# A fused attention and mixture-of-experts kernel: scoring and sending the first batch element inside attention's last group of heads

## The chip, the cores and the metric

The kernel runs on one core of a Trainium2 chip. The metric is device time in microseconds (us) of one execution, lower is better. TensorE is PE in the profile (PEld its weight loads), VectorE is DVE, ScalarE is ACT, GpSimd is POOL, SyncE is SP.

## The reference

The input x is 4 batch elements x 1024 rows x 128 columns in f32. The block is computed in three parts: half a step of an "ffn" block, a block with linear attention and an MLP, and half a step of the same "ffn" block again.

```python
x = x + 0.5 * ffn(layernorm(x))
x = x + attn(layernorm(x))      # elu(q)+1, elu(k)+1, sums over heads, then an MLP with gelu
x = x + 0.5 * ffn(layernorm(x))

def ffn(x):
    q, k, v = x @ w_qkv, 16 heads of 8
    o = softmax(causal(q @ k.T / sqrt(8))) @ v @ w_o
    h = layernorm(x + o, g1, b1)
    probs = softmax(h @ wg)                 # 8 experts
    top 2 experts for each row, weights renormalised
    moe = sum of w * (gelu(h @ w1[e] + bb1[e]) @ w2[e] + bb2[e])
    return layernorm(h + moe, g2, b2)
```

## The kernel before

The program is `ffn("f1")` and then `ffn("f2")`. Each is a block `attention`, then a block `experts`; `f1` is preceded by a first layernorm. The linear attention with its MLP has no block of its own: it is computed inside the experts of `f1` (`linear = tag == "f1"`), so those steps hold more work. Between blocks all engines meet.

**Attention** goes through 16 groups (4 batch elements x 4 groups of 4 heads). All engines walk one list, `SCHEDULE`, built by `schedule()` from the hand-written order `STEP` of 72 places. Item kinds: `S` scores for the row maxima (PE, reduced by DVE), `MT` maxima turned and subtracted from q (PE, DVE), `ST` transposed scores (PE) and their exponential (ACT), on the diagonal followed by a mask that POOL applies (L818), `PV` the product with the values (PE), `CP` and `OT` the sums copied and turned back, `NO` the division, by DVE (L740) and POOL (L823), which completes `o` of one batch element. `NO` of batch element 0 is complete after group 3 of 16, that of element 3 at the very end. `S` runs one group ahead, so in the last group only `ST`, `PV`, `CP`, `OT` are left and DVE has little to do. PE results for DVE go through two units of two PSUM banks; results for ACT through three banks in turn; an item waits until its unit or bank is emptied. The last group is the pass n = 15 of the loop over `STEP`.

**The front** of the experts prepares one group of rows (8 tiles of 128 rows, that is one batch element; a quad `m` is 4 tiles, two quads make a group): turn `o` (PE, ACT), multiply by w_o (PE), add to xn and take moments (DVE L1262, `row_moments`), square root (ACT L400, `deviations`), normalise (DVE, `normalise_rows`), turn again (PE, ACT L1242), router product (PE L1158), softmax exponent (ACT), `choose` the top two (DVE), `rank` (PE), `place_rows` (DVE L470 to L510, the place of each row is written at L502 and L503). Beside it POOL scales and shifts the rows (`shift_rows`), and then `send` scatters them to memory by expert: 16 indirect DMAs per group (L439, two per tile).

**The experts** then work on 23 blocks of 128 rows a group. For each block SP loads the expert's weights (L1029, 578 KB) and the rows (L1018), PE turns the rows, multiplies by w1 (`up`, L1066), ACT applies gelu (L1185), PE multiplies by w2 (`down`, L1076), DVE adds the bias (L1317, `results`), ACT stores. SP has six weight buffers and loads six blocks ahead, but loads of weights behind the first rows of a group wait in the same queue for `sent` of that group. The loop is over steps `n` and nine places `k` in each; every engine goes through `n`, `k` in the same order:

```python
FRONT_STEP = [-2, -1, 2, 4]      # the step n in which the front of group 0, 1, 2, 3 is done
STEPS = range(FRONT_STEP[0], QUAD + (C if linear else A))    # QUAD = 8, A = 2, C = 4
```

Group g's blocks lie in steps 2g and 2g+1. In the experts of `f1` they fill 13 of the 18 places, in those of `f2` all 18. So steps -2 and -1 hold only the fronts of groups 0 and 1; the blocks start in step 0. The sends of a group are issued by POOL one step after its front. Lag A = 2: in step n quad m = n - 2 is gathered back by eight indirect DMAs (POOL L1430), combined (DVE L1280) and normalised. In `f1` lag BB = 3 is the linear attention (POOL outer products L1445, PE sums over heads L1113 as `kv0` and `kv1` at places 1 and 2, DVE `attend` L1292 to L1303 for tiles 0, 1 at place 1 and tiles 2, 3 at place 2) and lag C = 4 the MLP.

In a place PE does its blocks' items but the last `down`, then the other stages, then that last `down`; DVE likewise takes the last `results` of a place at its end. A `down` waits until the result two blocks before has been taken.

Of the kernel before, what the change touches and what calls it, by code (L numbers as in the profile page):

```python
# [23 lines left out]
AX = mybir.AxisListType  # L24
# [84 lines left out]
BANKS_OF = {"ST": 2, "P": 1, "V": 1}  # L109
UNIT_KINDS = ("S", "MT", "OT")  # L110
# [3 lines left out]
def schedule():  # L114
# [6 lines left out]
    for n in range(GROUPS + 1):  # L121
# [3 lines left out]
        for d, kind, x, y in STEP:  # L125
# [28 lines left out]
EXP_BANK = {(it.n, it.x): it.eu for it in SCHEDULE if it.kind == "ST" and it.y == 1}  # L154
VALUES_BANK = {(it.n, it.x): it.eu for it in SCHEDULE if it.kind == "V"}
# [4 lines left out]
def program(nc, q_x, ln1_w, ln1_b, wq, bq, wk, bk, wv, bv, wo, bo, ln2_w, ln2_b, fc_w, fc_b, proj_w, proj_b,  # L160
            w_qkv, w_o, g1, b1, wg, w1, bb1, w2, bb2, g2, b2, consts, out):
    with ExitStack() as ctx:
# [163 lines left out]
        def normalise(dve, par, out_tile, in_tile):  # L326
# [3 lines left out]
            for t in range(4):  # L330
# [32 lines left out]
                                   "centred"), QUAD)  # L363
        each_group = dict.fromkeys(("chosen", "ranked", "placed", "ex_ready"), GROUPS_OF)
        each_group.update(unranked=GROUPS_OF)
# [173 lines left out]
        def attention_of(tag, mine):  # L539
# [68 lines left out]
            with nc.Block() as block:  # L608
                @block.tensor
                def _(pe):  # L610
                    for it in SCHEDULE:
# [57 lines left out]
                        elif it.kind == "PV":  # L669
# [13 lines left out]
                            last.then_inc(pv_done, 1)  # L683

                @block.scalar
                def _(act):
                    act.wait_ge(ones, 1)
                    for it in SCHEDULE:
# [29 lines left out]
                        elif it.kind == "OT":  # L718
                            b, g = divmod(n, NG)
                            act.wait_ge(unit_full, it.du + 1)  # L720
                            if b and (g, it.x) == (0, 0):
# [5 lines left out]
                                                 ACT.Copy).then_inc(unit_done[it.du % 2], 1)  # L727

                @block.vector
                def _(dve):  # L730
# [5 lines left out]
                    for it in SCHEDULE:  # L736
                        if it.kind == "NO":
                            b = it.n // NG
                            emptied(dve, SUMS_UNIT[it.n, 1])
                            nc.vector.reciprocal(rs[:, :, :], sums[:, :, :, HD]).then_inc(inverse, 1)  # L740
                        n = it.n
# [28 lines left out]
                        elif it.kind == "MT":  # L770
                            if it.x == 0 and n >= 2:
# [4 lines left out]
                                                    ALU.subtract).then_inc(unit_done[it.du % 2], 1)  # L776

# [26 lines left out]
                def _(pool):  # L804
                    nc.gpsimd.memset(va[:, :, :, HD:VW1], 1.0).then_inc(ones, 1)
                    for it in SCHEDULE:
# [13 lines left out]
                        elif it.kind == "NO":  # L820
# [5 lines left out]
                                ALU.mult).then_inc(normed, 1)  # L826

# [76 lines left out]
        def experts(tag, own, sem):  # L904
# [11 lines left out]
            FRONT_STEP = [-2, -1, 2, 4]  # L916
# [5 lines left out]
            STEPS = range(FRONT_STEP[0], QUAD + (C if linear else A))  # L922
# [66 lines left out]
            for n in STEPS:  # L989
                for k in range(LAST):  # L990
# [9 lines left out]
                    for use, place_ in (("turn_f", 1), ("prod_f", 2), ("turn_zf", 4), ("logits", 5)):  # L1000
                        if place_ == k:
                            ring += [(use, q) for q in front_at(n)]
                    if k == 7 and group_at(n) is not None:
                        ring.append(("ranks", group_at(n)))
# [4 lines left out]
            with nc.Block() as block:  # L1009
# [26 lines left out]
                def _(pe):  # L1036
# [43 lines left out]
                    for n in STEPS:  # L1080
                        for k in range(LAST):
# [58 lines left out]
                            for m in front_at(n):  # L1140
                                q = m % QUADS_OF
                                if k == 1:
                                    turned("turn_f", m, four(o, m)).then_inc(s["turned_f"], 1)
                                if k == 2:
                                    done(pe, "otf_ready", m)
                                    at = bank_of("prod_f", m)
# [4 lines left out]
                                if k == 4:  # L1151
                                    done(pe, "norm4", m)
                                    turned("turn_zf", m, four(o, m)).then_inc(s["turned_zf"], 1)
                                if k == 5:
                                    done(pe, "htf_ready", m)
                                    at = bank_of("logits", m)
# [4 lines left out]
                            if k == 7 and group_at(n) is not None:  # L1161
                                done(pe, "chosen", group_at(n))
                                rank(bank_of("ranks", group_at(n)) * BANK).then_inc(s["ranked"], 1)
# [345 lines left out]
```

## Time and profile before

| | us |
|---|---|
| median of 3 runs | 2183.38 |
| lowest, highest | 2180.88, 2193.83 |
| the profiled execution, span | 2185.9 |
| the profiled execution, its own time | 2187.69 |
| mean granted TensorE clock in it | 0.851 |
| PE busy | 1668.3 (76%) |
| DVE busy | 1394.4 (64%) |
| ACT busy | 1189.0 (54%) |
| POOL busy | 690.4 (32%) |

The span is the first to the last instruction; the execution's own time is 1.8 us longer. Busy shares are averages over stages with different limits. The granted clock 1.00 is 2.4 GHz, 0.50 is 1.2 GHz; a row between the two means that part of its stretch ran at either level. In the rows below `x8` counts merged instructions, and the bracket at the end is the idle time of that engine just before, with what ended it.

### The profile page before, as it was taken

To read this page: it belongs to the slowest core of one execution; us is meant where nothing else is said; L and a number is where in the kernel's file an instruction comes from. 1 tells how busy PE (TensorE), PEld (TensorE's weight loads), DVE (VectorE), ACT (ScalarE), POOL (GpSimd) and SP (SyncE) were. 2 spreads that over 40 slices of the span, in tenths; PEclk is the share of its full clock that TensorE was granted. 3 is DMA by queue.
4 is the path that set the end of the run, shared out by engine and by line. 5 is a ranking of instruction groups with operands and counts; after the bars stand their busy time and mean duration, and the time that the engine had idled before them with its cause. 6 is when DMAs were issued, how large, how long until landed. Compare 5 with 4: busy or idle time off the path is not lost. (4 is left out here: it accounts for less than half of the span.)

```text
span 2185.9 us, 37423 instructions
## 1 busy us (share of the span) xinstructions
PE 1668.3 (76%) x11682; PEld 1023.6 (47%) x11682; DVE 1394.4 (64%) x4516; ACT 1189.0 (54%) x2877; POOL 690.4 (32%) x930
## 2 busy tenths in 40 slices
PE   3478999999858666769766449999999984976680
PEld 1223333433348665658545223333343334966680
DVE  5557888889251466776697457787788925353342
ACT  2156787877525535646532217777677762554350
POOL 1012232322262343543343012222232226244623
PEclk9579999999759778989888658898899986987895
DMA  3382212120039542636100021212202002975681
GB/s 81 58 196 40 41 24 46 18 43 1 1 100 326 165 160 79 200 93 207 42 10 1 10 43 26 43 27 31 39 16 45 1 1 100 351 228 193 226 286 33
DMA packets 132062, 198.36 MB, mean 91 GB/s; under 512 B 21106, under 2 KB 95900, under 8 KB 131868
## 3 DMA queue, kind: packets, MB, share of 16 engines
q1 hardware_dynamic: 91736, 164.35, 27.2%
q0 software_dynamic: 8192, 16.79, 2.5%
q10 hardware_dynamic: 31940, 14.85, 2.4%
q8 instruction: 95, 1.56, 0.3%
q14 instruction: 99, 0.81, 0.1%
HBM read 137.96 MB, written 33.31 MB: 78 GB/s over the span
## 5 line engine op out<-in xcount | busy, mean ns | idle before, releaser
L713 ACT ACTIVATE f_pt<-ps 128x512 f32<-128x512 f32 (+3 forms) x1536 | 658.9, 501 | 304.5 <-PE ps L666 296.3
L757 DVE CUSTOM_DVE_ANT_0 f_junk<-ps,sb_mask 128x256 bf16<-128x256 f32 (+3 forms) x1024 | 451.1, 486 | 136.8 <-PE ps L637 133.5
L666 PE MATMUL ps<-f_qt,f_ka 32*128 32x512 f32 (+3 forms) x1536 | 452.2, 457 | 34.0 <-ACT f_pt L713 31.6
L637 PE MATMUL ps<-f_ka,f_qs 32*128 32x512 f32 (+3 forms) x1536 | 354.2, 469 | 70.9 <-DMA f_ka<-f_raw 39.5
L680 PE MATMUL ps<-f_pt,f_va 128*9 128x512 f32 (+3 forms) x3072 | 349.7, 530 | 0.1
L763 DVE TENSOR_REDUCE f_partial<-ps 128x2 f32<-128x1024 f32 x256 | 309.5, 1219 | 30.6 <-PE ps L637 28.7
L666 PEld LDWEIGHTS ps<-f_qt,f_ka 32*128 32x128 f32 x1536 | 209.4, 192 | 232.8 <-ACT f_pt L713 196.1
L1185 ACT ACTIVATE f_experts_h<-ps,f_experts_wb 128x128 f32<-128x128 f32 x736 | 210.2, 375 | 188.3 <-PE ps L1066 179.5
L637 PEld LDWEIGHTS ps<-f_ka,f_qs 32*128 32x128 f32 x1536 | 153.5, 197 | 310.3 <-DVE f_partial L763 80.6
L816 POOL TENSOR_TENSOR sb_gate<-sb_cst 128x1 f32<-128x1 f32 x256 | 49.4, 193 | 680.1 <-ACT f_pt L713 680.1
L1076 PE MATMUL ps<-f_experts_wb,f_experts_h 128*128 128x128 f32 x1472 | 212.4, 291 | 29.3 <-ACT f_experts_h L1185 15.2
L1066 PE MATMUL ps<-f_experts_xbt,f_experts_wb 128*128 128x128 f32 x1472 | 218.8, 297 | 8.9 <-DMA f_experts_wb<-weights 8.7
L1076 PEld LDWEIGHTS ps<-f_experts_wb,f_experts_h 128*128 128x128 f32 x1472 | 194.5, 205 | 36.1 <-ACT f_experts_h L1185 17.8
L1066 PEld LDWEIGHTS ps<-f_experts_xbt,f_experts_wb 128*128 128x128 f32 x1472 | 200.0, 211 | 14.2 <-DMA f_experts_wb<-weights 13.3
L1430 POOL DMA_INDIRECT f_experts_yab<-rows_out,sb_place x128 | 126.8, 990 | 187.2 <-DMA rows_out<-f_experts_yb 151.3
L818 POOL TENSOR_SCALAR_AFFINE_SELECT f_pt<-f_pt 128x512 f32<-128x512 f32 x256 | 162.4, 635 | 34.1 <-issue 0.2
L439 POOL DMA_INDIRECT rows_in<-sb_o,sb_place x128 | 125.0, 977 | 59.5 <-issue 35.7
L1058 PE MATMUL ps<-sb_cst,f_experts_xb 128*128 128x128 f32 x184 | 57.0, 310 | 111.3 <-ACT f_experts_xbt L1173 61.9
L1317 DVE TENSOR_TENSOR f_experts_yb<-ps,f_experts_wb 128x128 f32<-128x128 f32 x184 | 51.4, 289 | 138.9 <-PE ps L1076 106.5
L400 ACT ACTIVATE sb_sds<-sb_ves 128x4 f32<-128x4 f32 x64 | 12.3, 203 | 177.1 <-DVE sb_ves L396 177.0
L1113 PE MATMUL ps<-f_experts_pr,sb_cst 128*128 128x144 f32 x512 | 80.7, 326 | 23.5 <-POOL f_experts_pr L1445 23.5
L1113 PEld LDWEIGHTS ps<-f_experts_pr,sb_cst 128*128 128x128 f32 x512 | 79.8, 227 | 34.8 <-issue 33.8
(170 smaller groups left out, 2050.1 us busy)
## 6 DMA issues: line engine op xcount, KB each, us to landing
f_experts_wb<-weights SPq DMA_DIRECT2D x184, 578.0 KB, 5.4
f_experts_xb<-rows_in SPq DMA_DIRECT2D x184, 64.0 KB, 5.1
rows_out<-f_experts_yb ACTq DMA_DIRECT2D x184, 64.0 KB
f_qs<-f_hi SPq DMA_DIRECT2D x256, 32.0 KB
f_ka<-f_hi SPq DMA_DIRECT2D x256, 32.0 KB
rows_in<-sb_mask SPq DMA_DIRECT2D x4, 1472.0 KB
f_xt<-sb_ft SPq DMA_DIRECT2D x8, 512.0 KB, 2.9
f_qs<-f_raw SPq DMA_DIRECT2D x128, 32.0 KB
```

Source lines behind the costliest of these rows:

```text
L637: last = nc.tensor.matmul(ps[:, c0:c0 + kk1 - kk0], qs[strip(h), g, i * P:(i + 1) * P], ka[strip(h), g, kk0:kk1], start=True, stop=True)
L666: nc.tensor.matmul(bank(bank_at(it, a), width), ka[strip(h), g, j * P:(j + 1) * P], qt[strip(h), n % 2, c0:c0 + width], start=True, stop=T ...
L680: last = nc.tensor.matmul(ps[STRIP * h:STRIP * h + VW1, col:col + width], va[:, j, g * G4 + h, :], pt[:, slot(n, (half, j)), h, 0:width], ...
L713: nc.scalar.activation(pt[:, slot(n, it.x), head_of(it, a), 0:width], bank(bank_at(it, a), width), ACT.Exp, scale=SCALE).then_inc(bank_don ...
L757: last = nc.vector.tensor_tensor_reduce(junk[:, it.du % 2, a, 0:width], ps[:, at + a * BANK:at + a * BANK + width], mask[:, BANK - width:B ...
L763: nc.vector.tensor_reduce(partial[:, i - 4, x, 2 * it.y:2 * it.y + 2], both, AX.X, ALU.max).then_inc(unit_done[it.du % 2], 1)
L818: nc.gpsimd.affine_select(out=corner, in_=corner, compare_op=ALU.is_ge, fill=0.0, base=0, pattern=[[0, G4], [1, P]], channel_multiplier=-1 ...
L1066: last = nc.tensor.matmul(ps[:, col:col + ROWS], wb[:, b % W_PLACES, c * P:(c + 1) * P], xbt[:, b % T_PLACES, :], start=True, stop=True)
L1076: last = nc.tensor.matmul(ps[:, col:col + P], h1[:, b % 2, c, j * P:(j + 1) * P], wb[:, b % W_PLACES, w_at:w_at + D], start=c == 0, stop=c ...
L1113: last = nc.tensor.matmul(ps[:, at:at + 2 * HD * VW].rearrange("p (t n) -> p t n", t=2), ident, pr1[:, 2 * i:2 * i + 2, h, :, :].rearrange ...
L1185: last = nc.scalar.activation(h1[:, b % 2, c, :], ps[:, col:col + ROWS], ACT.Gelu_apprx_tanh, bias=wb[:, at, BB1_AT + c:BB1_AT + c + 1])
L1430: nc.gpsimd.indirect_dma_start(yab[:, m % 2, t, i, :], None, rows_out[g][:, :], bass.IndirectOffsetOnAxis(ap=place[:, 4 * m + t, i:i + 1], ...
```

## The change

The front of group 0 (batch element 0) moves from step -2 of the experts into the last group of attention, as new items of `SCHEDULE` with their own kinds: `FT` turn, `FP` product with w_o and moments, `FS` square roots, `FN` normalise, `FZ` turn, `FH` scale and shift on POOL, `FL` router product, `FE` exponent, `FC` choose, `FR` rank and place, `FD` the sends of one tile each, at places 43, 46, ... 64. They use attention's units and banks. The front of group 1 moves from step -1 to step 0, beside the first blocks of group 0, so its sends move from step 0 to step 1. Steps -2 and -1 are gone. `attend` goes from places 1 and 2 to places 2 and 3 of each step, and there ahead of the front and of the MLP's DVE work; the PE sums it reads stay where they were. Wherever a count was kept per quad or group of the front in the experts, it starts one group later.

```diff
+BANKS_OF = {"ST": 2, "P": 1, "V": 1, "FT": 1, "FZ": 1}
+UNIT_KINDS = ("S", "MT", "OT", "FP", "FL", "FR")
+LAST_STEP = GROUPS - 1
+FRONT = [
+    (LAST_STEP, 2, "FT", 0), (LAST_STEP, 4, "FT", 1), (LAST_STEP, 8, "FP", 0), (LAST_STEP, 15, "FS", 0), (LAST_STEP, 18, "FN", 0),
+    (LAST_STEP, 22, "FZ", 0), (LAST_STEP, 23, "FZ", 1), (LAST_STEP, 24, "FH", 0), (LAST_STEP, 24, "FH", 1),
+    (LAST_STEP, 29, "FL", 0), (LAST_STEP, 30, "FE", 0), (LAST_STEP, 32, "FC", 0), (LAST_STEP, 38, "FR", 0),
+    *((LAST_STEP, 43 + 3 * t, "FD", t) for t in range(8)),
+]
...
+        for place_, (d, kind, x, y) in enumerate(STEP):
+            order += [(0, front_kind, i, 0) for step_, at, front_kind, i in FRONT if (step_, at) == (n, place_)]
...
+                        elif it.kind == "FP":                                                  # PE
+                            pe.wait_ge(bank_done, FRONT_BANK["FT", 1] + 1)
...
+                        elif it.kind == "FR":
+                            done(pe, "chosen", n)
+                            rank(unit_at(it)).then_inc(unit_full, 1)
...
+                        elif it.kind == "FS":                                                  # ACT
+                            for m in range(QUADS_OF):
+                                deviations(act, m, 4)
...
+                        elif it.kind == "FE":
+                            emptied(act, FRONT_UNIT["FL"])
+                            nc.scalar.activation(ex[:, :, :], ex[:, :, :], ACT.Exp).then_inc(s["ex_ready"], 1)
...
+                        if it.kind == "FN":                                                    # DVE
+                            for m in range(QUADS_OF):
+                                normalise_rows(dve, m)
+                        if it.kind == "FC":
+                            choose(dve, 0)
...
+                        elif it.kind == "FD":                                                  # POOL
+                            if it.x == 0:
+                                pool.wait_ge(s_fill, 16 * FILLS)
+                            send(pool, 0, it.x)
...
-            FRONT_STEP = [-2, -1, 2, 4]
+            FRONT_STEP = [None, 0, 2, 4]
...
-            STEPS = range(FRONT_STEP[0], QUAD + (C if linear else A))
+            STEPS = range(QUAD + (C if linear else A))
...
+                            if linear:
+                                for m in quads_at(n, BB):
+                                    if k in (2, 3):
+                                        for t in (2 * k - 4, 2 * k - 3):
+                                            attend(m, t)
                             for m in front_at(n):
                                 front(m, k)
...
-                                for m in quads_at(n, BB):
-                                    if k in (1, 2):
-                                        for t in (2 * k - 2, 2 * k - 1):
-                                            attend(m, t)
```

## Rows read from the trace of the kernel before

**Rows 1.** Stretches: length, busy time by engine, granted clock, DMA share, GB/s.

```profile
596.00:644.00 48.00, 23.46 (x115) 20.89 (x115) 30.02 (x164) 12.21 (x19) 24.49 (x25) 0.57 0.12 39
...
1760.00:1798.00 38.00, 31.40 (x196) 11.29 (x194) 3.37 (x10) 23.34 (x59) 9.41 (x19) 0.85 0.00 1
1798.00:1848.00 50.00, 23.19 (x115) 20.56 (x115) 31.31 (x168) 13.25 (x19) 26.23 (x25) 0.57 0.14 43
1848.00:1897.00 49.00, 46.94 (x385) 45.31 (x386) 12.89 (x46) 26.30 (x92) 15.05 (x16) 0.96 1.01 365
```

**Rows 2.** Timeline, attention of f2 to the first block: start, length, engine, line.

```profile
1798.09 1.94 PE L323 MATMUL ps<-sb_cst,sb_o 128*128 128x128 f32 x8 [3.71 <-PEq L608]
...
1800.68 1.28 ACT L400 ACT_TABLE_LOAD   x1
...
1806.68 0.21 ACT L400 ACTIVATE sb_sds<-sb_ves 128x4 f32<-128x4 f32 x1 [2.05 <-DVE sb_ves L396]
...
1821.43 0.16 DVE L503 SCALAR_TENSOR_TENSOR sb_place<-sb_both,sb_first 128x8 uint32<-128x8 f32 x1
1821.88 1.05 POOL L439 DMA_INDIRECT rows_in<-sb_o,sb_place  x1 [7.52 <-DVE sb_place L503]
...
1841.11 1.04 POOL L439 DMA_INDIRECT rows_in<-sb_o,sb_place  x1 [0.30 <-issue]
...
1843.44 1.96 SPq L1018 DMA_DIRECT2D f_experts_xb<-rows_in  x4
...
1848.72 1.51 PE L1066 MATMUL ps<-f_experts_xbt,f_experts_wb 128*128 128x128 f32 x6
```

**Rows 3.** Timeline, the same passage in f1.

```profile
596.38 1.94 PE L323 MATMUL ps<-sb_cst,sb_o 128*128 128x128 f32 x8 [3.71 <-PEq L608]
...
619.63 0.16 DVE L503 SCALAR_TENSOR_TENSOR sb_place<-sb_both,sb_first 128x8 uint32<-128x8 f32 x1
...
644.42 1.93 PE L1066 MATMUL ps<-f_experts_xbt,f_experts_wb 128*128 128x128 f32 x8
```

**Rows 4.** Timeline, DVE and POOL in the last group of f2.

```profile
1760.49 0.69 DVE L775 TENSOR_TENSOR f_qt<-f_qs,ps 128x512 fp32r<-128x512 f32 x1 [0.45 <-PE ps L649]
...
1791.77 0.63 POOL L818 TENSOR_SCALAR_AFFINE_SELECT f_pt<-f_pt 128x512 f32<-128x512 f32 x1
1795.78 1.96 POOL L823 TENSOR_TENSOR sb_o<-f_sums,f_rs 128x1024 f32<-128x1024 f32 x1 [3.38 <-DVE f_rs L740]
```

**Rows 5.** Timeline of f2: blocks at both ends of step 2; combines in steps 2, 3, 6, 7.

```profile
1898.79 1.13 PE L1066 MATMUL ps<-f_experts_xbt,f_experts_wb 128*128 128x128 f32 x8
...
1921.09 1.14 DVE L1280 SCALAR_TENSOR_TENSOR f_experts_acc<-f_experts_yab,sb_part,sb_o 128x128 f32<-128x128 f32 x4 [3.83 <-DMA f_experts_yab<-rows_out,sb_place]
...
1944.56 1.16 PE L1066 MATMUL ps<-f_experts_xbt,f_experts_wb 128*128 128x128 f32 x8 [0.34 <-DMA f_experts_wb<-weights]
...
1957.54 1.14 DVE L1280 SCALAR_TENSOR_TENSOR f_experts_acc<-f_experts_yab,sb_part,sb_o 128x128 f32<-128x128 f32 x4
...
2089.92 1.14 DVE L1280 SCALAR_TENSOR_TENSOR f_experts_acc<-f_experts_yab,sb_part,sb_o 128x128 f32<-128x128 f32 x4
...
2116.44 1.14 DVE L1280 SCALAR_TENSOR_TENSOR f_experts_acc<-f_experts_yab,sb_part,sb_o 128x128 f32<-128x128 f32 x4
```

**Rows 6.** Timeline of f1: first gather of group 0 and first combine.

```profile
704.17 0.98 POOL L1430 DMA_INDIRECT f_experts_yab<-rows_out,sb_place  x1 [38.64 <-DMA rows_out<-f_experts_yb]
...
715.63 1.14 DVE L1280 SCALAR_TENSOR_TENSOR f_experts_acc<-f_experts_yab,sb_part,sb_o 128x128 f32<-128x128 f32 x4 [15.96 <-DMA f_experts_yab<-rows_out,sb_place]
```

**Rows 7.** Waits of DVE in 700 to 1250 us: total, times, longest.

```profile
DVE f_experts_pr L1292 <- PE ps L1113: 60.2, 9, 10.4
```

**Rows 8.** Timeline, DVE in step 7 of f1: first and last lines of attend.

```profile
1052.44 1.35 DVE L1292 TENSOR_TENSOR f_experts_pr<-f_experts_feat,ps 128x1152 f32<-128x1152 f32 x1 [8.67 <-PE ps L1113]
...
1060.15 0.69 DVE L1350 TENSOR_TENSOR sb_x<-sb_x,f_experts_gs 128x512 f32<-128x512 f32 x1
...
1069.76 0.29 DVE L1303 TENSOR_TENSOR f_experts_os<-f_experts_res,f_experts_den 128x128 f32<-128x128 f32 x1
```

More of the change, by code:

```diff
@@ L776, in _ @@
                                                     ALU.subtract).then_inc(unit_done[it.du % 2], 1)
+                        elif it.kind == "FP":
+                            for q in range(2):
+                                m = 2 * n + q
+                                last = nc.vector.tensor_tensor(four(xn, m), four(xn, m), quad((at // BANK) + q), ALU.add)
+                            last.then_inc(unit_done[it.du % 2], 1)
+                            dve.drain()
+                            for m in (2 * n, 2 * n + 1):
+                                row_moments(dve, m)
+                        elif it.kind == "FL":
+                            logits = ps[:, at:at + TILES_OF * E].rearrange("p (t e) -> p t e", e=E)
+                            nc.vector.tensor_reduce(peak[:, :], logits, AX.X, ALU.max)
+                            dve.drain()
+                            nc.vector.tensor_tensor(ex[:, :, :], logits, each(peak[:, :]), ALU.subtract).then_inc(unit_done[it.du % 2], 1)
+                        elif it.kind == "FR":
+                            place_rows(dve, n, at, unit_done[it.du % 2])
                 @block.sync
@@ L1234, in _ @@
                                 if k == 1:
[L1235 to L1236 removed]
+                                    done(act, "turned_f", m - QUADS_OF)
+                                    nc.scalar.activation(otf[:, q, :], bank(ring_bank("turn_f", m - QUADS_OF)), ACT.Copy).then_inc(s["otf_ready"], 1)
                                 if k == 2:
@@ L1260, in front @@
                         if k == 2:
-                            done(dve, "f_product", m)
-                            nc.vector.tensor_tensor(four(xn, m), four(xn, m), quad(ring_bank("prod_f", m)), ALU.add).then_inc(s["f_summed"], 1)
+                            done(dve, "f_product", m - QUADS_OF)
+                            nc.vector.tensor_tensor(four(xn, m), four(xn, m), quad(ring_bank("prod_f", m - QUADS_OF)), ALU.add).then_inc(s["f_summed"], 1)
                             dve.drain()
@@ L1387, in _ @@
                                 if k == 8:
-                                    done(dve, "ranked", group_at(n))
-                                    place_rows(dve, group_at(n), ring_bank("ranks", group_at(n)) * BANK, s["unranked"])
+                                    done(dve, "ranked", group_at(n) - 1)
+                                    place_rows(dve, group_at(n), ring_bank("ranks", group_at(n) - 1) * BANK, s["unranked"])
                             if linear:
@@ L1418, in _ @@
                         pool.wait_ge(s["ones"], 1)
-                        pool.wait_ge(s_fill, 16 * FILLS)
                     def gather(m):
@@ L1457, in _ @@
                         for m in front_at(n):
-                            done(pool, "turned_zf", m)
+                            done(pool, "turned_zf", m - QUADS_OF)
                             shift_rows(pool, m)
```

73 lines of the change are left out of this document (52 added, 21 removed).

## The prediction

> **What bounds the kernel now.** I read the busy times by stretch first. From 596 to 644 us and from 1798 to 1848 us, between attention and the first expert block of each half, no engine is busy for more than 63% of the time, PE for less than half, and its granted clock is 0.57, so most of its passes run at 1.2 GHz. Right behind, PE is busy for 46.9 of 49 us at 0.96 with the DMA share at 1.01: once blocks flow, PE and the weight loads are both full [rows 1]. So the two passages are chains of latencies, and I follow them in the timeline. In `f2` the first turn of `o` starts at 1798.09, the places of group 0 are written at 1821.43, the sixteen sends start at 1821.88 and the last at 1841.11, SP's row loads follow at 1843.44 and the first `up` starts at 1848.72 [rows 2]. That is 50.6 us: 23.5 of front (1821.6 - 1798.1), about 20 of sends at (1841.11 - 1821.88) / 15 = 1.28 us each, 2.3 until they have landed and 5.3 to the first block. In `f1` the same is 644.42 - 596.38 = 48.0 us [rows 3]. The diff removes both passages, 98.6 us, from between the stages; the question is what it puts in elsewhere.
>
> **Attention's last group.** Its last maxima leave DVE at 1761, POOL's last mask is done at 1792.40, and the division of batch element 3 ends at 1797.74 [rows 4]. In this group DVE is busy for 3.4 of 38 us, POOL for 9.4, ACT for 23.3 [rows 1]. The new items run in that order on every queue, so I lay the chain out:
>
> - `FT` can start at about 1762, behind the first `ST`. The front needs 23.5 us with nothing beside it [rows 2], which gives 1785.5 for the places.
> - Interleaving adds to it. `FS` stops ACT until the moments are there, as ACT's second square root waited 2.05 us here [rows 2]; everything behind it, the exponentials of the group, waits too, then needs its table back (1.28 us, the load in [rows 2]), and some exponentials of the order stand before `FZ` and before `FE`. I count 1.3 for the table, 4 for eight to ten exponentials of about 0.3 to 0.5 us, and 2 for PE at the lower clock: places at 1793. Bounds: 1785.5 with no delay, 1800 with twice that delay.
> - Then POOL. Behind the places stand 16 x 1.28 = 20.5 us of sends, and the masks of the last three diagonal products are queued between them: the one of (1, 5) behind two tiles, that of (1, 6) behind six, that of (1, 7) behind all eight. Three masks with their gates are 3 us. So the last mask ends at 1793 + 23.5 = 1816.5, not at 1792.4, and the last `PV`, `CP`, `OT` and the division wait for it. From mask to experts it is 1798.09 - 1792.40 = 5.7 us [rows 2, 4]. The experts start at 1822.2, 24 later than now.
>
> This is the wait that takes the place of the one removed: the sends are not hidden, they move in front of a mask. What stays behind the start: weights and rows, 5.3 us from the row loads to the first `up` [rows 2]. First block at 1827.5 instead of 1848.7: **21.2 us** gained in `f2`. The `f1` passage is 2.6 shorter and its last group the same list; I take **20 us**. Bounds for each: 14 to 29.
>
> On the table load the trace has a row: 1.28 us, directly behind a copy [rows 2]. The Trainium skill (ScalarE: Activation LUTs, What ACT_TABLE_LOAD costs) puts 1.38 us of drain on top of each switch. By that page two switches per attention would be 2.8 us longer, and the whole sum 5.5 us longer; I stay with the row, as nothing idle stands ahead of that load.
>
> **The front of group 1 in step 0.** In the old step -1 it ran beside the sends of group 0 and cost nothing. In step 0 it shares PE with blocks that keep PE full. Its own PE work is half of 23.2 us at clock 0.57 [rows 1], that is 23.2 / 2 x 0.57 = 6.6 us at full clock: the lower bound, 7. Step 2 has the same front beside 12 blocks: it takes 1944.56 - 1898.79 = 45.8 us, while the 23 blocks of group 0 took 1898.79 - 1848.72 = 50.1 us or 2.18 each, so 12 would take 26: 20 us extra, including the combine and DVE's wait of 3.83 for the gather [rows 2, 5]. From combine to combine it is 36.5 us in step 2 and 26.5 in step 6 without a front [rows 5], so the later half of the front alone costs 10. In step 0 there is no combine, and stalls of PE let the weight loads run up to six blocks ahead. I take **12 us** for each of the two halves, bounds 7 and 19. Named parts: ACT held behind square roots and two pairs of table loads, `choose` and `place_rows` on DVE in front of `results`, PE waiting for `htf`.
>
> **The sends of group 1 in step 1.** They start when step 0 ends and take 20.5, and 2.3 + 5.3 more to the first block of group 1: 28 us, beside 11 blocks x 2.18 = 24 us in `f2`. Weight loads of group 1 stand behind that wait on SP. In `f1` step 1 has seven blocks, and POOL gathers group 0 behind these sends; now that gather waits for stores until 704.17 and the combine is at 715.63 [rows 6]. Placed at the end of step 0, the sends (20.5) are done about when the stores land (7 blocks, 15 us, and some 6 for the last stores). Cost: **1 us** each, bounds 0 and 6. Since the first combine waits for gathers in both halves [rows 5, 6], what the first block gains reaches the rest one to one.
>
> **`attend` one place later.** DVE now waits 60.2 us in nine waits for these sums [rows 7]. In step 7 it waits 8.67 until 1052.44, and `attend` for four tiles ends at 1070.05 with the sum into `x` (1060.15) between the pairs, covering PE's second sums [rows 8]. Later, that work comes first: but the last `results` of place 1 also needs PE behind the same first sums, so DVE's idle time isn't filled. The four tiles end some 3 us later where blocks are many; where DVE waited for the second sums, moments and norm are now done before, some 1.5 us gained; where PE is behind anyway, nothing. **0 us**, bounds -8 and +20 over the eight steps. The bookkeeping by group costs nothing, and the removed wait for `s_fill` was long over.
>
> **Sum.** 21.2 + 20 - 2 x 12 - 2 x 1 - 0 = 15.2 us gained of 2187.69: 2172.5 for such an execution. The profiled one is 4.3 above the median of the runs, so the median becomes 2183.4 - 15.2 = **2168 us**, -0.7%. A difference under 1% is about what a measurement of this kernel can't tell from no change.
>
> **Rivals.**
> 1. *The blocks hide the front.* In step 0 the weight loads are the limit (share 1.01), six buffers absorb PE's stalls, and the front costs 1 or 2 us. For it: no combine, no gather in step 0. Against it: PE is busy 96% there too [rows 1]. Gain 21.2 + 20 - 2 x 2 = 37 to 41: **2144**.
> 2. *`attend` costs: slower.* Mechanism: the last `results` of place 2 and those of place 3 now stand beside 14.6 us of `attend`, 3.65 a tile; PE's `down` waits for them, so weights come free later and the step grows. If each of the eight steps grows by 5.5, that is +44 - 15: **2212**. It decides from (15 + 22) / 8 = 4.6 us a step on. Against it: 60 us of DVE's time are waits [rows 7].
> 3. *The chain in attention slips so far that it frees nothing:* ACT's stop at `FS` and PE's at `FR` wait for each other's queues, places at 1812. Gain 2, less 26 for front and sends, plus part of the stretch that PE then no longer does elsewhere: **2190**.
> 4. *DVE's wait for the sums is filled after all,* 3 us in eight steps: **2144**, the same time as rival 1 by another way.
>
> **Chances.** Forecast 0.5 (its own range 2155 to 2182), rival 1 0.2, rival 2 0.12, rival 3 0.13, rival 4 0.05. Over 1% faster is below 2161.5: rivals 1 and 4 and a quarter of the forecast, 0.37. Over 1% slower is above 2205: rival 2 and a little of rival 3, 0.14. Within 1%: 0.49. The range takes in rivals 1 and 4 and the bounds of the terms, and leaves rival 2 out: 2138 to 2198.
>
> **What the new profile would show.** The places of group 0 written about 32 us after the last maxima; POOL's sends back to back with the masks between them and PE idle before the last `PV`; the experts' first block 5 us after their start; 12 blocks of step 0 taking 38 us in `f2`; DVE's waits for the sums no smaller in total. The forecast fails if the last mask isn't what ends attention, if step 0 takes under 30 or over 45 us, or if the steps of `f1` from 3 to 9 change in length by over 2 us each.

## The result and the profile after

The changed kernel takes **2222.6 us** (median of four runs, 2214.3 to 2228.4); the kernel before took 2187.8 beside it. The ratio is **1.0154, 95% interval 1.0111 to 1.0198**: slower, where I forecast 0.7% faster. Once more on another chip, in twelve runs, it was 1.0080 (1.0043 to 1.0118). So the loss is real and its size is 0.8 to 1.5%, 17 to 35 us. Some executions fall into a slower state; ratios leave them out, medians don't. The profiled execution has a span of 2212.5 us (before 2185.9) at a granted clock of 0.848 (0.851).

I cut both executions at events that each kernel has: DVE's subtraction behind the last but one set of maxima (the prediction's "last maxima"), the first `up` (the first block), and the first and last combine. A combine stands for the start of its step: from one to the next is one step of the experts. These are their rows in the trace of the kernel before that were not yet shown.

```profile
555.20 0.69 DVE L775 TENSOR_TENSOR f_qt<-f_qs,ps 128x512 fp32r<-128x512 f32 x1 [0.45 <-PE ps L649]
...
834.13 3.80 DVE L1280 SCALAR_TENSOR_TENSOR f_experts_acc<-f_experts_yab,sb_part,sb_o 128x128 f32<-128x128 f32 x4 [6.15 <-DMA f_experts_yab<-rows_out,sb_place]
913.57 1.14 DVE L1280 SCALAR_TENSOR_TENSOR f_experts_acc<-f_experts_yab,sb_part,sb_o 128x128 f32<-128x128 f32 x4
...
1136.98 4.98 DVE L1280 SCALAR_TENSOR_TENSOR f_experts_acc<-f_experts_yab,sb_part,sb_o 128x128 f32<-128x128 f32 x3
1304.00 0.69 DVE L775 TENSOR_TENSOR f_qt<-f_qs,ps 128x512 fp32r<-128x512 f32 x1
...
1874.59 1.06 PE L1066 MATMUL ps<-f_experts_xbt,f_experts_wb 128*128 128x128 f32 x8
```

And the same events in the timeline of the changed kernel, whose lines are numbered 13 to 83 higher. They answer to the rows just above and to [rows 3] to [rows 6]; 1892.53 is the first block behind step 0 of `f2`, 1925.23 the first of group 1.

```profile
575.81 0.69 DVE L835 TENSOR_TENSOR f_qt<-f_qs,ps 128x512 fp32r<-128x512 f32 x1 [0.45 <-PE ps L662]
...
650.87 1.93 PE L1149 MATMUL ps<-f_experts_xbt,f_experts_wb 128*128 128x128 f32 x8
...
732.38 1.14 DVE L1363 SCALAR_TENSOR_TENSOR f_experts_acc<-f_experts_yab,sb_part,sb_o 128x128 f32<-128x128 f32 x4 [20.15 <-DMA f_experts_yab<-rows_out,sb_place]
...
849.21 2.94 DVE L1363 SCALAR_TENSOR_TENSOR f_experts_acc<-f_experts_yab,sb_part,sb_o 128x128 f32<-128x128 f32 x1 [3.72 <-DMA f_experts_yab<-rows_out,sb_place]
938.38 1.14 DVE L1363 SCALAR_TENSOR_TENSOR f_experts_acc<-f_experts_yab,sb_part,sb_o 128x128 f32<-128x128 f32 x4
...
1173.26 4.97 DVE L1363 SCALAR_TENSOR_TENSOR f_experts_acc<-f_experts_yab,sb_part,sb_o 128x128 f32<-128x128 f32 x3
1343.04 0.69 DVE L835 TENSOR_TENSOR f_qt<-f_qs,ps 128x512 fp32r<-128x512 f32 x1
...
1892.53 1.06 PE L1149 MATMUL ps<-f_experts_xbt,f_experts_wb 128*128 128x128 f32 x8
...
1925.23 2.07 PE L1149 MATMUL ps<-f_experts_xbt,f_experts_wb 128*128 128x128 f32 x8 [3.56 <-DMA f_experts_wb<-weights]
...
1945.43 1.14 DVE L1363 SCALAR_TENSOR_TENSOR f_experts_acc<-f_experts_yab,sb_part,sb_o 128x128 f32<-128x128 f32 x4
```

The differences make this table, in us. Each column is one profiled execution; "after, again", `attend` back and both last are experiments 5, 1 and 8.

| stretch | before | after | after, again | `attend` back | both last |
|---|---|---|---|---|---|
| start to last maxima of `f1` | 555.2 | 575.8 | 566.5 | 575.5 | 554.6 |
| to first block | 89.2 | 75.1 | 74.9 | 75.1 | 79.4 |
| to first combine | 71.2 | 81.5 | 82.5 | 84.9 | 68.1 |
| to last combine | 421.4 | 440.9 | 441.4 | 420.5 | 420.9 |
| to first maxima of `f2` | 167.0 | 169.8 | 169.6 | 167.6 | 166.6 |
| to last maxima of `f2` | 456.5 | 439.5 | 446.2 | 442.6 | 442.3 |
| to first block | 88.2 | 72.3 | 72.3 | 72.4 | 80.0 |
| to first combine | 72.4 | 90.6 | 87.5 | 87.9 | 70.5 |
| to the end | 264.8 | 267.1 | 265.9 | 262.6 | 262.9 |

The passages, from last maxima to first block, gain 14.1 and 15.9 us, 30.0. From first block to first combine 10.3 and 18.2 go, 28.5. The combines of `f1` stand 19.5 further apart. What is left, 2.8 behind the last combine of `f1`, 2.3 to the end and 20.6 - 17.0 in attention, brings the sum to the 26.6 between the spans. The 20.6 and 17.0 are not the change's: the last section comes back to them.

**The passage of `f2` in the changed kernel** gave 16 and not 21. The timeline of DVE, POOL, PE and SP:

```profile
1782.51 0.69 DVE L835 TENSOR_TENSOR f_qt<-f_qs,ps 128x512 fp32r<-128x512 f32 x1 [0.45 <-PE ps L662]
...
1814.51 0.17 DVE L515 TENSOR_SCALAR sb_place<-sb_first 128x8 uint32<-128x8 f32 x1
...
1815.54 1.06 POOL L452 DMA_INDIRECT rows_in<-sb_o,sb_place  x1 [5.96 <-issue]
...
1831.74 0.97 POOL L452 DMA_INDIRECT rows_in<-sb_o,sb_place  x1 [0.30 <-issue]
1832.73 0.21 POOL L891 TENSOR_TENSOR sb_gate<-sb_cst 128x1 f32<-128x1 f32 x1
1834.44 0.64 POOL L893 TENSOR_SCALAR_AFFINE_SELECT f_pt<-f_pt 128x512 f32<-128x512 f32 x1 [1.50 <-issue]
1835.22 1.04 PE L693 MATMUL ps<-f_pt,f_va 128*9 128x256 f32 x8 [8.08 <-POOL f_pt L893]
1835.23 0.99 POOL L452 DMA_INDIRECT rows_in<-sb_o,sb_place  x1 [0.15 <-issue]
...
1841.60 0.64 POOL L893 TENSOR_SCALAR_AFFINE_SELECT f_pt<-f_pt 128x512 f32<-128x512 f32 x1 [1.32 <-issue]
1842.38 0.62 PE L693 MATMUL ps<-f_pt,f_va 128*9 128x128 f32 x8 [4.42 <-POOL f_pt L893]
...
1849.96 2.05 SPq L1101 DMA_DIRECT2D f_experts_xb<-rows_in  x4
...
1854.82 1.93 PE L1149 MATMUL ps<-f_experts_xbt,f_experts_wb 128*128 128x128 f32 x8
```

To be seen are the sends of group 0, the masks among them, and PE idle for 8.08 and 4.42 us until POOL comes to a mask. The chain is the one that the prediction laid out. A mask between two sends costs 3.49 us (1831.74 to 1835.23) where a send alone takes 1.27, so 2.2 and not 1.

**The sends of group 1 in `f1`**, from the timeline of SP, POOL and PE. SP has loaded weights up to 703.6; the next row load stands behind the last send.

```profile
700.32 3.23 SPq L1112 DMA_DIRECT2D f_experts_wb<-weights  x3
...
710.74 1.16 PE L1159 MATMUL ps<-f_experts_wb,f_experts_h 128*128 128x128 f32 x8 [0.40 <-ACT f_experts_h L1268]
...
716.56 0.96 POOL L452 DMA_INDIRECT rows_in<-sb_o,sb_place  x1 [0.30 <-issue]
...
718.80 1.78 SPq L1101 DMA_DIRECT2D f_experts_xb<-rows_in  x4
...
720.76 0.47 PE L1141 MATMUL ps<-sb_cst,f_experts_xb 128*128 128x128 f32 x1 [8.86 <-DMA f_experts_xb<-rows_in]
```

**The waits around the sums over heads.** First DVE of the kernel before in 700 to 1250 us (beside [rows 7]), then PE of the changed kernel in step 4, 849.2 to 938.4, and in steps 6 to 8, 1001.9 to 1173.3. Columns: total, times, longest.

```profile
DVE f_experts_yb L1317 <- PE ps L1076: 23.3, 13, 5.2
```

```profile
PE ps L1175 <- DVE f_experts_pr L1375: 5.5, 1, 5.5
...
PE ps L336 <- DVE f_experts_os L1386: 12.1, 2, 6.3
```

In the same steps before, the first wait was not there; the second, in 975.5 to 1137.0, was this:

```profile
PE ps L323 <- DVE f_experts_os L1303: 4.3, 1, 4.3
```

DVE in 725 to 1290 us of the changed kernel:

```profile
DVE f_experts_yb L1400 <- PE ps L1159: 82.2, 26, 10.3
...
DVE f_experts_pr L1375 <- PE ps L1196: 11.6, 1, 11.6
```

DVE's 60.2 us of waiting for the sums are down to 11.6, but its waits for PE's `down` grew from 23.3 to 82.2. Together they are 93.8 us where they were 83.5: nothing was filled. With `attend` later, DVE comes to the result of a block first, and most of the same idle time is booked there. With `attend` alone moved (experiment 2) the two rows are 11.0 and 81.2, with it put back (experiment 1) 57.5 and 23.4.

### The profile page after: what moved, and what is told of

Same layout as the page of the kernel before. It is cut to its first block and busy times, and to the rows that moved or that the text cites. A ratio compares the mean times of both kernels' runs of the same rounds, so it can differ in the third digit from the quotient of the medians.

```text
span 2212.5 us, 37420 instructions
## 1 busy us (share of the span) xinstructions
PE 1669.0 (75%) x11682; PEld 1023.2 (46%) x11682; DVE 1383.7 (63%) x4512; ACT 1193.5 (54%) x2881; POOL 693.4 (31%) x930
## 5 line engine op out<-in xcount | busy, mean ns | idle before, releaser
L1159 PE MATMUL ps<-f_experts_wb,f_experts_h 128*128 128x128 f32 x1472 | 213.0, 292 | 26.0 <-ACT f_experts_h L1268 19.2
L693 PEld LDWEIGHTS ps<-f_pt,f_va 128*9 128x9 f32 x3072 | 46.4, 89 | 114.3 <-issue 60.5
```

The source lines that it names most:

```text
L693: last = nc.tensor.matmul(ps[STRIP * h:STRIP * h + VW1, col:col + width], va[:, j, g * G4 + h, :], pt[:, slot(n, (half, j)), h, 0:width], ...
L1159: last = nc.tensor.matmul(ps[:, col:col + P], h1[:, b % 2, c, j * P:(j + 1) * P], wb[:, b % W_PLACES, w_at:w_at + D], start=c == 0, stop=c ...
```

## Experiments

**1. `attend` put back.** L1465 to L1469 are taken out of the changed kernel and the four old lines stand behind the sums into `x` again. So both parts of this move are undone, the place and the order within it. Two lines of each:

```
-    if k in (2, 3):
-        for t in (2 * k - 4, 2 * k - 3):
+    if k in (1, 2):
+        for t in (2 * k - 2, 2 * k - 1):
```

> The changed kernel with `attend` put back at places 1 and 2, behind the sums into `x`; everything else of the change stays. Theory A (the later `attend` costs): the combines of `f1` go from 732.38 to 1173.26 us in the changed kernel, 440.9 us, against 421.4 before, so the seven steps shrink by about 19 us, and the time falls by about 20 from 2222.6 to about 2203. Rival (the later `attend` is free, and the steps grow for another reason, as the granted clock or the front): the combines stay 440 us apart and the time within 5 us of 2222.6.

Ratio to before 1.0002 (0.9957 to 1.0047), 2187.4 us. First to last combine 420.5 us, step 4 79.7. Theory A is borne out in the stretches, by 20.4 us. The time fell by 35 and not 20 from the first 2222.6; from the 2207.4 of experiment 5 it is 20. Without the late `attend` nothing is gained or lost that shows, within 0.5%.

**2. `attend` alone moved**, in the kernel before, with the same two lines and the place ahead of the front.

> The kernel before with nothing changed but `attend`, at places 2 and 3 and ahead of the front. Theory A: about 20 us slower than before, 2208 us, the growth in the steps of `f1` from the second combine on, most of it in the step of the front of group 3 (79.4 us from combine to combine before, 89.2 after). Rival (free by itself, dear only beside the other parts): 2188 us, and the same 421 us from the first to the last combine.

Ratio 1.0066 (1.0021 to 1.0112), 2204.8 us; 437.0 us between the combines where it was 421.4, step 4 89.2 where it was 79.4. The cost belongs to this part by itself: 16 to 20 us, about half of it in one step.

**3. The front of group 1 ahead of the first block.**

```
-FRONT_STEP = [None, 0, 2, 4]
+FRONT_STEP = [None, -1, 2, 4]
...
-STEPS = range(QUAD + (C if linear else A))
+STEPS = range(-1, QUAD + (C if linear else A))
```

> The changed kernel with the front of group 1 back in a step of its own ahead of the first block, its sends then in step 0. Each half pays a front with nothing beside it, about 20 us (23.5 in the row of before, a little less as nothing is sent in front of it). Theory B (front in step 0 and sends in step 1 cost 20 in `f2`, 37.7 us for 12 blocks where it was 25.9 and 32.7 for the other 11 where it was 24.2; and 16 in `f1`): these come back, and the time stays about equal, 2222 to 2228. Rival, the price of the prediction (13 each half): 2236. Rival (the blocks hide the front, and something else makes them slow): 2255.

2198.8 us, ratio 1.0057 (1.0030 to 1.0083), with the late `attend` in it. That is 23 us under theory B, which started from 2222.6, and 8.6 under the 2207.4 of experiment 5. First block at 89.4 and 91.5 us behind the last maxima, first combine 68.8 and 71.3 behind that: 158.2 and 162.8 together, against 156.6 and 162.9 in the changed kernel, 160.4 and 160.6 before. Wherever this front is put, in a step of its own or beside the blocks, the first combine comes at the same time. But two things move together here, the front and its sends. In a step of its own the front costs 14.3 and 19.2 us (89.4 and 91.5 against 75.1 and 72.3), beside the blocks 13.2 and 8.5 (experiment 10). So in `f2` the blocks do hide part of it, and the later sends cost about as much.

**4. The front of group 0 one group earlier in attention.**

```
-LAST_STEP = GROUPS - 1
+LAST_STEP = GROUPS - 2
```

> The changed kernel with one constant changed: the front of group 0 and its sends stand in attention's group 14 of 16 and not in the last one. Theory C (what ends attention in the changed kernel is POOL's queue of sends ahead of its masks, and the front itself is cheap beside other work): the last group is as long as before, the first block comes 38 + 5 us after the last maxima and not 72, so 28 gained each half, and the front costs about 10 in a full stage: 2222.6 - 36 = about 2187. Rival (in a stage where PE is busy for 95% of the time each stop of ACT and each send ahead of a mask costs in full, over 23 us): 2212 or more.

2237.3 us, ratio 1.0233 (1.0183 to 1.0283): the rival. The first block comes 57.6 and 60.9 us behind the last maxima, 17.5 and 11.4 sooner. But the group in which the front now stands takes 54.2 us in `f1` where 27.2 is the rule, and 54.8 in `f2`. The maxima of `f1`, and busy times by stretch with the granted clock ahead of the DMA share:

```profile
530.11 0.69 DVE L835 TENSOR_TENSOR f_qt<-f_qs,ps 128x512 fp32r<-128x512 f32 x1 [0.44 <-PE ps L662]
...
557.32 0.69 DVE L835 TENSOR_TENSOR f_qt<-f_qs,ps 128x512 fp32r<-128x512 f32 x1 [0.45 <-PE ps L662]
...
611.52 0.69 DVE L835 TENSOR_TENSOR f_qt<-f_qs,ps 128x512 fp32r<-128x512 f32 x1 [0.46 <-PE ps L662]
```

```profile
550.00:562.00 12.00, 11.74 (x95) 4.44 (x95) 10.19 (x30) 8.79 (x21) 2.60 (x7) 1.00 0.01 1
562.00:574.00 12.00, 7.91 (x60) 3.98 (x53) 9.54 (x43) 6.32 (x13) 1.18 (x3) 0.82 0.00 1
574.00:586.00 12.00, 11.90 (x57) 6.63 (x55) 6.92 (x18) 4.94 (x12) 6.67 (x8) 0.50 0.00 0
```

PE idles for 4.09 us of the second stretch, the clock falls in it, and in the third PE is busy for 11.90 of 12 at 1.2 GHz: part of what the front stops is paid again at half clock.

**5. The changed kernel again**, beside the kernels of experiments 6 to 8.

> The changed kernel once more, unaltered, on the same chip as the three beside it, to have its size without a change of chip: its own part, `attend` (19 us less in `f1` when put back), explains 19 of the 33 us that it was slower. If the passages gained and the front and sends lost add up to nothing, as with `attend` put back (ratio 1.0002), it should stand 16 to 20 us over before, ratio 1.008; if 1.015 comes again, 15 us more are lost where the parts meet.

2207.4 us, ratio 1.0080: what `attend` alone explains. The first four runs were some 15 us longer at a granted clock of 0.836 to 0.848; here the ten behind the ratio have 0.844 to 0.854, and what makes the clock differ is open. The two columns of the changed kernel agree within 3.2 us in every stretch but those of attention (9.3 and 6.7).

**6. `attend` late only in steps without a front.**

```
-if k in (2, 3):
-    for t in (2 * k - 4, 2 * k - 3):
+late = 0 if n in FRONT_STEP else 1
+if k in (1 + late, 2 + late):
+    for t in (2 * (k - late) - 2, 2 * (k - late) - 1):
```

> The changed kernel with `attend` one place late in the steps without a front only; in step 4 (and 2, where there is none to do) it is at places 1 and 2 again. Theory D (in a step with a front the bank of kv0 stands in front of the third product of the MLP in the ring, so PE, in order, waits 5.5 us for the late sums and everything behind it shifts): step 4 goes back from 89.2 to about 80 us between its combines, steps 6 to 8 stay 2 to 5 us longer each than before, `f1` from first block to attention 692 to 682. Rival (DVE's time as such, the same in every step): step 4 loses no more than the others, 2 to 3 us.

2194.9 us, ratio 1.0026 (0.9979 to 1.0073). First to last combine 432.0, step 4 83.5. PE's wait of 5.5 at L1175 is gone. Theory D holds for 5.7 of the 9.8 us of step 4; in its place stands a wait of 10.5 for ACT's copy of a block's rows, 5.3 with `attend` back. In this kernel `attend` is at its old places in step 4 but still ahead of the front and of the sums into `x`; whether the 3.8 us above the 79.7 of experiment 1 come from that order, no run shows. Steps 6 and 7 keep 65.4 and 56.3 us (61.4 and 53.3 with `attend` back), with `attend` late in both.

**7. Masks ahead of the sends**, `attend` back. The sends of the first two tiles stay where they are, the other twelve go behind the last mask.

```
-*((LAST_STEP, 43 + 3 * t, "FD", t) for t in range(8)),
+*((LAST_STEP, 43 + 3 * t if t < 2 else 71, "FD", t) for t in range(8)),
```

> The changed kernel with `attend` put back, and in the last group the sends of tiles 2 to 7 behind the last mask and not between the masks. Theory E (POOL's queue as a whole bounds attention's end: sixteen sends, three masks, the division; each change from send to mask costs about 2 us more than the send): two changes less and the last products beside the sends, the time from last maxima to first block goes from 72.4 to about 68 us in `f2`, 75 to 71 in `f1`; the time 2180, as 4 us each are gained. Rival (the masks behind the sends are what costs, and without them attention ends at 38 us again): first block at 50 to 55 us, 2150.

First block at 70.3 and 70.5 us behind the last maxima, 4.8 and 1.8 less; ratio 0.9994 (0.9954 to 1.0034), so theory E as to the passage, and nothing that shows in the time. Most of what the sends cost stays when the masks are done ahead of twelve of them: the division of the last batch element is POOL's too, and in `f2` it starts 0.03 us behind the last send.

**8. Both fronts in attention's last group**, `attend` back. Items of the front carry their group; those of group 1 are put behind group 0's and beside its sends, POOL shifts its rows at the start of the experts and sends them in step 0.

```
+FRONT += [(LAST_STEP, at, kind, i, 1) for at, kind, i in (
+    (34, "FT", 0), (35, "FT", 1), (39, "FP", 0), (60, "FS", 0), (61, "FN", 0), (66, "FZ", 0), (66, "FZ", 1),
+    (70, "FL", 0), (71, "FE", 0), (71, "FC", 0))] + [(GROUPS, 0, "FR", 0, 1)]
...
-FRONT_STEP = [None, 0, 2, 4]
+FRONT_STEP = [None, -1, 2, 4]
...
+for m in range(QUADS_OF, 2 * QUADS_OF):
+    shift_rows(pool, m)
```

> The changed kernel with `attend` put back, and the front of group 1 in attention's last group too, behind that of group 0 and beside its sends, where PE waits 8.1 and 4.4 us for masks; its rows are shifted by POOL and sent in step 0. Theory F (what the change gains in the passage it pays back in steps 0 and 1, because a front and sixteen sends that were hidden before are hidden no more: last maxima to first combine is 160.4 and 160.6 us before and 156.6 and 162.9 after): with both hidden, the first block stays at 72 to 76 us and the first combine comes 70 to 72 behind it, 15 us less in each half: 2187 - 30 = 2157. Rival (first combine is bound by something else, as POOL's sends and gathers in a row, or the chain in attention grows by what step 0 loses): 2180 to 2195.

2149.1 us, ratio **0.9855** (0.9793 to 0.9916). The rows of the last maxima, the first block and the first combine of `f1`:

```profile
554.64 0.69 DVE L837 TENSOR_TENSOR f_qt<-f_qs,ps 128x512 fp32r<-128x512 f32 x1 [0.46 <-PE ps L664]
...
634.07 1.93 PE L1151 MATMUL ps<-f_experts_xbt,f_experts_wb 128*128 128x128 f32 x8
...
702.22 1.14 DVE L1365 SCALAR_TENSOR_TENSOR f_experts_acc<-f_experts_yab,sb_part,sb_o 128x128 f32<-128x128 f32 x4 [17.63 <-DMA f_experts_yab<-rows_out,sb_place]
```

147.6 us from maxima to combine, and 150.5 in `f2`, where it was 160.4 and 160.6 before, 160.0 and 160.3 with `attend` back. The second front makes attention's end 4.3 and 7.6 us later and takes 16.8 and 17.4 out of the way to the first combine. Theory F, with 12.4 and 9.8 us less where it had 15 each. The ratio says more than the stretches do: maxima to combine is 22.9 us shorter than before in both halves together, 1.0%, and attention was at the short end of its spread in this profile.

**9. The sends of group 1 one step later**, a first try, on top of experiment 8.

```
-sending = group_at(n - 1)
+sending = 1 if n == 1 else group_at(n - 1) if n > 1 else None
```

> The kernel with both fronts in the last group (both_last, 2149 us, ratio 0.9855), with one thing changed: the sixteen sends of group 1 wait on POOL for step 1, as in the changed kernel, and don't run in step 0. It prices them alone. Theory G (the first row load of group 1 stands in SP's queue behind the last send, and the weight loads behind that; in the changed kernel PE idles for 8.86 us and the last blocks of group 0 take 8.5 longer): first block to first combine goes from 68.1 and 70.5 to 77 to 79 us in both halves, the time to about 2165. Prediction's own price: 1 us each half, 2151. Rival (the first combine is set by the blocks, and what is lost at the group's change is taken back by the next blocks): under 3 us each half, 2153.

2161.9 us, ratio 0.9873 (0.9788 to 0.9958), 67.5 and 70.4 us from block to combine. This tells nothing of the price: POOL has nothing to do in step 0, so its first send started at 653.71, ahead of the first `up` at 654.24. Steps are an order in each queue and no time. As the first block and combine lie within 3 us of experiment 8, it is in effect that kernel once more.

**10. The same with a wait** in POOL's queue that holds the sends to the end of step 0.

```
+if n == 0:
+    done(pool, "y_made", 15 if linear else 11)
```

> The kernel with both fronts in the last group, once more with only the sends of group 1 later; this time POOL waits ahead of them for the result of block 15 of group 0 in `f1` and block 11 in `f2`, which is the end of step 0 as in the changed kernel (in sends_late nothing held them: they started 0.5 us ahead of the first block). Theory G: first block to first combine 68.1 and 70.5 us grows by 8 or so in each half, the time by 16. The prediction's price: 1 each. Rival (taken back by the next blocks): under 3 each.

2177.3 us, ratio 0.9992 (0.9950 to 1.0034). First block to first combine 71.7 and 79.4 us, in `f2` with the first send at this row:

```profile
1858.45 1.01 POOL L454 DMA_INDIRECT rows_in<-sb_o,sb_place  x1 [28.99 <-DVE f_experts_yb L1402]
```

So late sends cost 3.6 us in `f1` and 7.7 to 8.9 in `f2` (against 68.1 and 70.5 in experiment 8, 68.1 and 71.7 in 12). Theory G holds for `f2` alone. In `f1` 3.6 is no more than the 3.4 by which the changed kernel and experiment 1 differ in this stretch (81.5 and 84.9), so it is not clear of the spread. The rest of the 84.9 and 87.9 of `attend` back is the front in step 0: 13.2 and 8.5.

**11. Experiment 8 with the masks ahead of the sends.**

> both_last with the sends of tiles 2 to 7 behind the last mask in POOL's queue, as in masks_first, where the first block came 4.8 us sooner in `f1` and 1.9 in `f2`. Theory E: POOL's 16 sends, masks and division are the bound of attention's end here too: 2 to 5 us less in each half, 2142. Rival (with the second front PE and ACT are late for the last masks anyway, POOL waits for them with the sends still to do): nothing, or up to 8 us later in each half, 2149 to 2165.

2174.5 us, ratio 0.9943 (0.9911 to 0.9976): the rival. First block at 86.0 and 85.5 us, 6.6 and 5.5 later than in 8; in `f2` POOL waits 5.39 and 8.95 us for the exponentials of the last two masks, with twelve sends still to do:

```profile
1821.84 0.19 POOL L893 TENSOR_TENSOR sb_gate<-sb_cst 128x1 f32<-128x1 f32 x1 [5.39 <-ACT f_pt L756]
...
1831.75 0.19 POOL L893 TENSOR_TENSOR sb_gate<-sb_cst 128x1 f32<-128x1 f32 x1 [8.95 <-ACT f_pt L756]
```

**12. Experiment 8 again**, in twelve runs where it had four.

> The kernel with both fronts in the last group once more, in more rounds, for its size: 2149 us at a ratio of 0.9855 (0.9793 to 0.9916) the first time. By the stretches of its profile (29 us less than the changed kernel with `attend` put back, between last maxima and first combine and in the steps of `f2` behind it together) it is 0.986 to 0.990; if attention without a clock episode (997.0 us in all, 1018.1 there) made part of the first result, it is at the upper end.

2167.8 us, ratio **0.9945** (0.9905 to 0.9985): faster than before still, but less than at first. From maxima to combine 146.6 and 151.7, as then; attention took 10.1 us longer in this profile (564.7 to the last maxima of `f1`). By both, this version gains 0.5 to 1.5%; its stretches, 22.7 us shorter than before here, say 1.0%.

## Why the prediction was wrong

**The step that failed is the price of `attend` one place later: 0 forecast, about 19 us measured** (19.5 between the combines of `f1`, 20.4 when undone in experiment 1, 15.6 when done alone in experiment 2). The forecast reckoned when DVE ends the four tiles, 3 us later in some steps and 1.5 us gained in others, and put the sum at nothing. It named no wait of PE for them. That DVE's idle time isn't filled it had right; the sign it gave for that, waits for the sums no smaller in total, failed, since the idle time moved to another row (60.2 to 11.6, and 23.3 to 82.2).

What the runs show in its place is PE waiting for `attend`, in two ways. In a step with a front, the ring of three banks places the fourth and last product of the MLP's first layer on the bank of `kv0`. So PE, which works in order, waits 5.5 us for the first two tiles and takes everything behind it along: step 4 grew by 9.8. Steps 6 to 8 grew by 9.9 together (5.5, 2.6 and 1.8); there PE's turn of `os` waits 12.1 us where it waited 4.3. Steps 3 and 5 changed by -0.9 and 1.6. Experiment 6 shows the first wait as a cause, for 5.7 of the 9.8; the second is read from the profile and was not taken out by itself. Rival 2 named this side of the outcome, with another mechanism (`results` late) and an even 5.5 a step, 44 in all. That mechanism isn't there: PE's waits for `results` are 0.5 us in step 4, as before, and 2.2 in steps 6 to 8, where they were 3.3. The measured 19 is less than half of that, below the 37 from which it was to decide; it decided because the rest of the sum came to 1.5 and not to 15.

**The passages: 41.2 forecast, 30.0 measured**, 15.9 and 14.1, at the lower bound of 14. Here the mechanism was right and sizes were off. Its parts in `f2`: the first send 33.0 us behind the last maxima (forecast 32); the last mask done 26.7 behind that (1842.24; forecast 23.5), as three masks among sends cost 6.3 and not 3; 12.6 from there to the first block, not 11.0. The order of events was as forecast, and the mechanism of rival 3 did not occur.

**The front of group 1 in step 0: 12 each forecast.** Step 0 of `f2` took 37.7 us for its 12 blocks (1892.53 - 1854.82), 38 forecast, 25.9 before. By experiments 1 and 10 the front costs 13.2 in `f1` and 8.5 in `f2`. Both lie within the bounds of 7 and 19, and rival 1 (1 or 2 us) fell.

**The sends of group 1 in step 1: 1 each forecast, 3.6 and about 8 measured**, over the bound of 6 in `f2` and not clear of the spread in `f1`. The prediction compared the ends of the sends and the stores. What it left out is in its own words: row loads stand behind that wait on SP, and the weights behind them. PE idles 8.86 us at the change of group in `f1`, and the eleven blocks from 1892.53 to 1925.23 take 32.7 us, 24.2 before.

**The sum.** With the sizes measured: 30.0 gained, 28.5 lost around group 0, 19.5 and 2.8 lost behind it in `f1`, 2.3 in `f2`: 23 us slower, and 3.6 more in attention. Against the forecast of 15.2 faster that is 38.3: 19.5 from `attend`, 11.2 from the passages, 2.5 from front and sends (26 forecast, 28.5 measured) and 5.1 behind them, which the sum didn't have. Front and sends came out close partly by luck: by the prices of the experiments they are 33 to 34, and 3 of the rest is that the stretch before, with 71.2 us in `f1`, was that much longer than the 68.1 of experiment 8. The term of `attend` came out just inside its own bound of 20, which the range of 2138 to 2198 did not add to the others. Without the late `attend`, gain and loss cancel, shown by the ratio of 1.0002. My reading: before, the front of group 1 ran beside the sends of group 0, and its sends beside blocks; the change hides one front and takes the cover from the other, which has the same chain. Experiment 8, in which both have cover, is the one that gains, as this reading asks.

**The table load.** In the last group ACT's chain shows it without idle time on either side:

```profile
1790.42 0.87 ACT L754 ACTIVATE f_pt<-ps 128x384 f32<-128x384 f32 x2
1791.30 1.28 ACT L413 ACT_TABLE_LOAD   x1
1792.60 0.20 ACT L413 ACTIVATE sb_sds<-sb_ves 128x4 f32<-128x4 f32 x1
```

The exponentials end at 1791.29, and the square root starts 0.02 us behind the load. The Trainium skill (ScalarE: Activation LUTs, What ACT_TABLE_LOAD costs) adds 1.38 us of drain to each switch; this trace does not agree, and the prediction's choice of the row stands.

## What to carry to other kernels

Ask of a moved step who waits for its result and which buffer it frees, in each place it may meet; idle time on its own engine says nothing of that. When a chain is moved under cover, look at what it was covering itself: here a front and sixteen sends lost their cover, and only moving both chains gained. And compare stretches between events that both kernels have: a difference of 1% in the span was four terms of 15 to 30 us with either sign.

## What the hardware showed that I had not expected

**The clock falls in the middle of full work.** In attention of the changed kernel PE is busy almost without a gap, yet its clock goes to half, first in small stretches, then for 20 us on end. From 240 to 260 us the kernel before had clock 1.00, and 162 instructions of PE in 18.88 us where here 108 take 19.38. First the fall in the changed kernel, then 240 to 260 us in it and in the kernel before:

```profile
228.00:231.00 3.00, 2.93 (x18) 1.50 (x17) 1.86 (x9) 3.00 (x9) 0.83 (x2) 1.00 0.31 51
231.00:234.00 3.00, 2.79 (x19) 0.68 (x19) 2.17 (x5) 1.92 (x5) 0.00 (x0) 0.71 0.35 53
```

```profile
240.00:260.00 20.00, 19.38 (x108) 6.33 (x101) 12.16 (x42) 8.95 (x23) 3.33 (x8) 0.50 0.16 26
```

```profile
240.00:260.00 20.00, 18.88 (x162) 9.07 (x158) 16.46 (x54) 15.26 (x37) 6.33 (x13) 1.00 0.33 68
```

From 222 to 236 us, around the fall, all waits of PE add up to 0.6 us. Such stretches come and go between kernels whose attention is the same up to its last group: start to last maxima of `f1` is 554.6 to 576.7 us, attention of `f2` up to there 439.4 to 456.5. The length follows the clock. From 100 us to the last maxima of `f1` the granted clock is 0.95 in the shortest (experiment 8) and 0.89 in the longest (experiment 11); in `f2` it is 0.97 at 439.5 us (the changed kernel) and 0.92 at 456.5 (before). So one profile against another can be off by 20 us that have nothing to do with the change. What starts them is open. The Trainium skill (TensorE: Matmul & The Clock Gate, Part 1: The HAM clock gate) has full clock follow from a busy PE and half clock from an idle one; experiment 4 agrees, with PE busy for 7.91 of 12 us in the stretch of the fall. The stretch here does not: PE was busy for 2.93 of 3 us ahead of it.

**A mask behind a send is slow to start**: 1.32 to 1.50 us of idle time between its gate and it. In the kernel before, ahead of the mask at 1791.77 [rows 4], it is 0.14, the gate ending at 1791.63:

```profile
1791.44 0.19 POOL L816 TENSOR_TENSOR sb_gate<-sb_cst 128x1 f32<-128x1 f32 x1 [2.80 <-ACT f_pt L713]
```

I had priced three of them at 3 us in all.
